# Graph attention beside a selective scan: the running sum's rescaling done by ScalarE, scan products made for two halves at once

### What is the reference?

```python
# graph attention: per edge, softmax over the edges of one target, 4 heads of 64
exp_e = jnp.exp(e - jnp.max(e))
denom = jax.ops.segment_sum(exp_e, tgt, num_segments=n)
attn = exp_e / (denom[tgt] + 1e-16)
agg = jax.ops.segment_sum(proj[src] * attn[:, :, None], tgt, num_segments=n)
...
# scan: 256 channels, 16 states, 3125 steps
dA = jnp.exp(dt[:, :, None] * A)
dBx = (dt * xc)[:, :, None] * Bm[:, None, :]
def step(h, t):
    dA_t, dBx_t, C_t = t
    h = dA_t * h + dBx_t
    return (h, h @ C_t)
_, y = lax.scan(step, jnp.zeros((xc.shape[1], D_STATE), xs.dtype), (dA, dBx, Cm))
```

### Which lines change?

In the joint block (`scales_by_act=True`), the running sum's rescaling is no longer one VectorE operation at the group's start, but four ScalarE copies, one per head, placed in ScalarE's program behind the weighing of the group's second column (u = 1); they wait until all columns of the group before are added. The first layer's sum keeps VectorE's operation. In the scan, `fill` and `see` work on both halves m of a state at once, 1024 columns instead of twice 512, with the row of B or C broadcast over the halves. VectorE's order was fill, scan, see in each unit; it is now fill, scan in the unit of the first half, and scan, see in that of the second. Scans, decays and TensorE's sums stay one per unit. A path by which GpSimd could have made feeds, unused before, is gone.

```diff
+        if u == 1 and self.scales_by_act:
+            act.wait_ge(self.adds, g * GROUP)
+            act.wait_ge(self.first_run, 2)
+            for h in range(HEADS):
+                cells = slice(h * (HD + 1), (h + 1) * (HD + 1))
+                ins = act.activation(self.scaled[:, cells], self.run[:, (g - 1) % self.RUNS, GROUP - 1, cells], ACT.Copy, scale=self.weight[:, g % 2, h, 0:1])
+            ins.then_inc(self.scales, 1)
         if u == (3 if g + 2 < GROUPS else GROUP - 1) and g + 1 < GROUPS:
             self.power(act, g + 1)
...
             v.wait_ge(self.exped, g + 1)
             v.wait_ge(self.adds, g * GROUP)
-            v.tensor_tensor(heads(self.scaled[:]), heads(self.run[:, (g - 1) % self.RUNS, GROUP - 1, 0:HSUM]),
-                            self.weight[:, g % 2, :, 0].unsqueeze(2).to_broadcast([P, HEADS, HD + 1]), ALU.mult).then_inc(self.scales, 1)
+            if not self.scales_by_act:
+                v.tensor_tensor(heads(self.scaled[:]), heads(self.run[:, (g - 1) % self.RUNS, GROUP - 1, 0:HSUM]),
+                                self.weight[:, g % 2, :, 0].unsqueeze(2).to_broadcast([P, HEADS, HD + 1]), ALU.mult).then_inc(self.scales, 1)
...
-            v.wait_ge(self.feeds[m], i // KT + 1)
+            v.wait_ge(self.feeds, i // KT + 1)
             if i >= self.DEEP:
-                v.wait_ge(self.seens, i - self.DEEP + 1)
+                v.wait_ge(self.seens, (i - self.DEEP) // KT + 1)
...
-            if i >= self.DEEP:
-                v.wait_ge(self.scans, i - self.DEEP + 1)
-            v.tensor_tensor(self.feed[:, i % self.DEEP, 0:W], self.U[:, self.slot(c), m, 0:W], self.rows[:, n % self.SLOTS, 0, 0:W], ALU.mult).then_inc(self.feeds[m], 1)
...
-            v.tensor_tensor(self.seen[:, i % self.DEEP, 0:W], self.state[:, i % self.DEEP, 0:W], self.rows[:, n % self.SLOTS, 1, 0:W], ALU.mult).then_inc(self.seens, 1)
+            if n >= 2:
+                v.wait_ge(self.scans, (n - 1) * KT)
+            v.tensor_tensor(pair(self.feed, n, W), self.U[:, self.slot(c), :, 0:W], both(n, 0, W), ALU.mult).then_inc(self.feeds, 1)
+
+        def see(n):
+            W = self.cols(self.units[n * KT][0])
+            v.wait_ge(self.scans, (n + 1) * KT)
+            v.wait_ge(self.c_in[n % self.SLOTS], 16 * (n // self.SLOTS + 1))
+            if n >= 2:
+                v.wait_ge(self.sums, (n - 1) * KT)
+            v.tensor_tensor(pair(self.seen, n, W), pair(self.state, n, W), both(n, 1, W), ALU.mult).then_inc(self.seens, 1)
...
         fill(0)
-        fill(1)
         scan(0)
         for i, (c, s, m) in enumerate(self.units):
-            if i + 2 < len(self.units):
-                fill(i + 2)
-            if i + 1 < len(self.units):
+            if m == 0:
+                if i // KT + 1 < SPANS * STATES:
+                    fill(i // KT + 1)
                 scan(i + 1)
-            if c and s == 0 and m == 0:
-                finish(c - 1)
-            see(i)
+            else:
+                if i + 1 < len(self.units):
+                    scan(i + 1)
+                if c and s == 0:
+                    finish(c - 1)
+                see(i // KT)
             yield
...
-    summed = Sum(st, C, D, ed, banks[0:3], RING, shares)
+    summed = Sum(st, C, D, ed, banks[0:3], RING, shares, scales_by_act=True)
```

More of the change, by code:

```diff
@@ L505, with __init__ @@
     RUNS, TOPS = 2, 4
-    def __init__(self, st, C, D, ed, banks, ring, shares):
+    def __init__(self, st, C, D, ed, banks, ring, shares, scales_by_act=False):
+        self.scales_by_act = scales_by_act
         self.C, self.D, self.ed, self.RING, self.st, self.shares = C, D, ed, ring, st, shares
@@ L987 @@
     SLOTS, DEEP = 4, 4
-    POOL_FEEDS = ()
     SMALL = 1.0 / 64
@@ L1022, in __init__ @@
          self.omade, self.oout) = (sem(n) for n in names)
-        self.feeds = [sem(f"feeds{m}") for m in range(KT)]
+        self.feeds = sem("feeds")
         self.units = [(c, s, m) for c in range(SPANS) for s in range(STATES) for m in range(KT)]
@@ L1042, in load_bc @@
         if n >= self.SLOTS:
-            for m in range(KT):
-                sp.wait_ge(self.feeds[m], n - self.SLOTS + 1)
+            sp.wait_ge(self.feeds, n - self.SLOTS + 1)
         sp.dma_start(self.rows[:, n % self.SLOTS, 0, 0:self.cols(c)], self.D["bc"][s, at].partition_broadcast(P)).then_inc(self.b_in[n % self.SLOTS], 16)
         if n >= self.SLOTS:
-            sp.wait_ge(self.seens, (n - self.SLOTS + 1) * KT)
+            sp.wait_ge(self.seens, n - self.SLOTS + 1)
         sp.dma_start(self.rows[:, n % self.SLOTS, 1, 0:self.cols(c)], self.D["bc"][s + STATES, at].partition_broadcast(P)).then_inc(self.c_in[n % self.SLOTS], 16)
@@ L1189, in pe @@
                 out_tile(4 * (c - 1) + (s - 2) // 3)
-            pe.wait_ge(self.seens, i + 1)
+            pe.wait_ge(self.seens, i // KT + 1)
             pe.matmul(self.y_ps[m][:, 0:W], C["ident"][:], self.seen[:, i % self.DEEP, 0:W], start=False, stop=s == STATES - 1).then_inc(self.sums, 1)
@@ L1293, in gpsimd @@
         for i, (c, s, m) in enumerate(self.units):
[L1294 to L1298, removed]
-                if i >= self.DEEP:
-                    pool.wait_ge(self.scans, i - self.DEEP + 1)
-                pool.tensor_tensor(self.feed[:, i % self.DEEP, 0:W], self.U[:, self.slot(c), m, 0:W], self.rows[:, n % self.SLOTS, 0, 0:W], ALU.mult).then_inc(self.feeds[m], 1)
             yield
@@ L1368, in scan, with fill @@
             v.tensor_tensor_scan(self.state[:, i % self.DEEP, 0:W], self.decay[m][:, 0:W], self.feed[:, i % self.DEEP, 0:W], start, ALU.mult, ALU.add).then_inc(self.scans, 1)
[L1370 to L1374, removed]
+        pair = lambda a, n, W: a[:, n * KT % self.DEEP:n * KT % self.DEEP + KT, 0:W]
+        both = lambda n, which, W: self.rows[:, n % self.SLOTS, which:which + 1, 0:W].to_broadcast([P, KT, W])
+        def fill(n):
+            c, s, _ = self.units[n * KT]
+            W = self.cols(c)
             if s == 0:
```

### What did one profiled run look like?

One profiled execution on the slowest core, in us unless ns is written; L12 is line 12 of the kernel. 1 busy time (PEld: TensorE's weight loads), 2 busy tenths in 40 slices (PEclk: granted clock), 3 DMA queues, 4 the chain that ended last, 5 costly groups with the idle time before them and its releaser, 6 DMA issues. The chain is left out here.

```text
span 3000.8 us, 25822 instructions
## 1 busy us (share of the span) xinstructions
PE 1670.2 (56%) x5813; PEld 929.1 (31%) x5813; DVE 1943.2 (65%) x4098; ACT 1350.3 (45%) x4256; POOL 1074.4 (36%) x1042
## 2 busy tenths in 40 slices
PE   4200000002896717651666666664027999999998
PEld 4200000001674602220121222223014555556556
DVE  7978687777673517887999999996664331331321
ACT  3079788861220204453666666673134232333333
POOL 1767777733000367766444444443020000000000
PEclk9555555555896858875566656656568999999999
DMA  4256766642000456557676667664152000000000
GB/s 124 64 179 235 234 222 211 221 162 53 1 0 17 147 140 211 195 196 256 190 234 217 220 206 230 190 189 142 64 179 88 1 7 8 1 7 8 1 8 8
DMA packets 175991, 379.99 MB, mean 127 GB/s; under 512 B 36102, under 2 KB 94117, under 8 KB 162406
## 3 DMA queue, kind: packets, MB, share of 16 engines
q1 hardware_dynamic: 129446, 252.51, 24.6%
q0 software_dynamic: 46400, 125.94, 14.7%
HBM read 224.11 MB, written 154.24 MB: 126 GB/s over the span
## 5 line engine op out<-in xcount | busy, mean ns | idle before, releaser
L551 POOL DMA_INDIRECT later_got<-table_d,src_idx x416 | 478.6, 1150 | 402.1 <-ACT later_bank L572 253.4
L1191 PE MATMUL later_bank<-later_arena,ident 128*128 128x512 f32 (+1 forms) x448 | 370.9, 930 | 213.1 <-DVE later_arena L1390 213.0
L551 POOL DMA_INDIRECT first_got<-table_d,src_idx x416 | 403.2, 969 | 185.2 <-issue 120.3
L572 ACT ACTIVATE first_bank<-first_got,first_weight 128x65 f32<-128x65 f32 x1648 | 401.8, 299 | 72.9 <-DVE first_run L649 72.6
L2394 DVE SCALAR_TENSOR_TENSOR X<-tail_y_ps,tail_share,X 128x256 f32<-128x256 f32 x200 | 83.5, 477 | 345.8 <-PE tail_y_ps L2158 345.8
L572 ACT ACTIVATE later_bank<-later_got,later_weight 128x65 f32<-128x65 f32 x1216 | 306.2, 299 | 1.9 <-DVE later_run L649 1.9
L2247 ACT ACTIVATE tail_h<-tail_p,tail_shift,tail_scale 128x512 f32<-128x512 f32 (+1 forms) x224 | 151.6, 727 | 341.2 <-PE tail_p L2139 230.0
L1191 PEld LDWEIGHTS later_bank<-later_arena,ident 128*128 128x128 f32 x448 | 105.9, 287 | 460.0 <-DVE later_arena L1390 448.8
L1262 ACT ACTIVATE later_bank<-later_DT,later_a 128x512 f32<-128x512 f32 (+1 forms) x224 | 144.2, 644 | 225.8 <-DVE later_arena L1368 219.3
L1368 DVE TENSOR_TENSOR_SCAN later_arena<-later_bank,later_end,later_arena 128x512 f32<-128x512 f32 (+1 forms) x192 | 219.0, 1141 | 0.2 <-issue 0.2
L649 DVE SCALAR_TENSOR_TENSOR first_run<-first_run,same_prev,first_bank 128x260 f32<-128x260 f32 x360 | 171.8, 477 | 40.2 <-ACT first_bank L572 37.9
(11 more groups left out here) (439 smaller groups left out, 3261.5 us busy)
## 6 DMA issues: line engine op xcount, KB each, us to landing
sums_d<-first_run SPq DMA_DIRECT2D x52, 1056.0 KB, 4.5
sums_d<-later_run SPq DMA_DIRECT2D x52, 1056.0 KB, 5.2
later_rows<-bc_d SPq DMA_DIRECT2D x192, 256.0 KB, 4.8
first_got<-table_d,src_idx POOLq DMA_INDIRECT x416, 3.0
later_got<-table_d,src_idx POOLq DMA_INDIRECT x416
expert_w<-in_L_ffn_W SPq DMA_DIRECT2D x2, 2048.0 KB, 11.2
table_d<-first_out_rows SPq DMA_DIRECT2D x25, 132.0 KB, 1.7
table_d<-begin_out_rows SPq DMA_DIRECT2D x25, 132.0 KB, 2.0
```

What stands on the lines that cost most here:

```text
L551: pool.indirect_dma_start(self.got[:, slot, u, :], None, self.D["table"], bass.IndirectOffsetOnAxis(self.C["src_idx"][:, col:col + 1], 0)) ...
L572: ins = act.activation(self.lanes[n % self.LANES][:, cells], self.got[:, g % self.RING, u, cells], ACT.Copy, scale=self.weight[:, g % 2, h ...
L1191: pe.matmul(self.y_ps[m][:, 0:W], C["ident"][:], self.seen[:, i % self.DEEP, 0:W], start=False, stop=s == STATES - 1).then_inc(self.sums, 1)
```

### How long did it take before?

| | us |
| --- | --- |
| time, median of 3 | 3005.75 (3005.4 to 3007.87) |
| the profiled execution: time, span | 3002.5, 3000.8 |
| busy over the whole span: VectorE | 1943.2 (65%) |
| ScalarE | 1350.3 (45%) |
| TensorE matmul | 1670.2 (56%) |
| GpSimd | 1074.4 (36%) |
| the joint block's rescaling on VectorE, first and last start | 1118.8, 2036.3 |

### What was predicted before the run?

VectorE was taken to bound the kernel in the 34 groups beside the scan, busy 74.57 of 75 us. Pairing -13, rescaling -17 and waits +33 made +3 us: 3007 us, range 2988 to 3023.

### Did it help?

The edit cost 0.9% of the run time.

The kernel after takes 3033.78 us (median of 4, 3031.24 to 3034.56) against 3005.65 us (median of 4, 3005.4 to 3007.87): 28.1 us slower, a ratio of 1.009 with a 95% interval of 1.0073 to 1.0108. The span of the profiled execution is 3032.0 us.

A forecast was written before the change was run, and what follows sets the result against it.

The forecast's parts named there:

- The pairs: Scan's fills and products: merging halves saves 0.06 us for each of 2 x 112 merged products, 13 us less.
- VectorE's rescaling taken away: Group starts beside the scan: VectorE's copy holds it 0.51 us; removing 34 of them gives 17 us.
- The waits beside the scan: VectorE waits for ScalarE's late copies at the first adds of 16 of 34 groups, about 33 us in sum.
- the prediction's 1.6 and 2.8 us: VectorE's wait at a group's first add, by the unit's parity: with a merged product to do meanwhile, or nothing.
- a unit further: In the groups beside the scan other than the 16 of 34, ScalarE is a unit further; no wait counted.
- the prediction's rule: Group starts beside the scan: wait of 1.6 or 2.8 us, half a microsecond less where an add lies between.
- The first 18 groups: VectorE has idle time and multiplies its own columns meanwhile; effect put at nothing, less 2 us.
- The sum: Whole kernel: -13 - 17 + 33 = +3 us; 3007 us predicted, no clear change.
- The prediction's way to be slower: All 16 waits 2.8 us, ScalarE held for adds delays first 18 groups 0.5 us each: +24 us, 3030 us.

### Why was the prediction wrong?

The kernel became 28.1 us slower (3005.65 to 3033.78 us) because ScalarE's four rescaling copies, placed behind its weighing of a group's second column, come too late for VectorE, which cannot start the group without them. (The edges' values are summed column by column, eight columns to a group: ScalarE weighs a column, VectorE adds it. Beside that runs a scan in units; for each, ScalarE makes a decay from which VectorE's scan of up to 512 nodes is computed.) VectorE stands still 97 us for the copies in all. Measured again beside the other runs, the kernel before took 3003.81 us. With the pairing alone the kernel took 2991.68 us, with the rescaling on ScalarE alone 3038.76 us; with the whole change but the copies one place earlier in ScalarE's program, behind the first column, 2988.31 us. So the loss comes not from the pairs, and from the copies' place rather than their length: one place earlier, the same copies no longer make a loss, though some waits for them stay (12.5 us from group 19 on).

- **The pairs: right.** The prediction took 13 us off for merging two products of 512 columns into one of 1024, 0.06 us a time, with no new wait. Alone they brought 12.1 us by the medians (3003.81 to 2991.68) and 12.9 us in the scan's part of the trace. The Trainium skill ("VectorE: DVE Perf Modes", section on the TRN2 errata) says that a large tile pays the latency between instructions once and many small ones each time; it also gives (N+151)/0.96 ns for an fp32 tensor_tensor add of N elements. The trace agrees with both, for products: 0.68 and 1.22 us where that formula gives 0.69 and 1.22. But what a merge saves is less than twice 0.68 less 1.22 us, 0.14 us, as the next operation starts 0.07 to 0.09 us before a record ends. From start to start, on average, a product ahead of the scan takes 0.602 us before and a merged one 1.136 with the pairs alone, a product behind the scan 0.584 and 1.117: 0.07 and 0.05 us saved.
- **VectorE's rescaling taken away: right in size.** The prediction took 0.51 us off for each of 34 groups. With the copies moved one place ahead, the part from the first add of group 18 to that of the last group took 3.4 us less (621.92 us) than with VectorE's own rescaling (625.27 us). By 33 rescalings of 0.51 us, 16.8 us, less the 12.5 us of waits for ScalarE that stayed there, it would be 4.3 us.
- **The waits beside the scan: right in kind, too small.** The prediction saw that the copies stand behind a decay that itself waits for VectorE's last scan, and counted 33 us in 16 of 34 groups. They came to 51.5 us in 28 of 34. Fourteen of the 16 groups agree in the main, 33.3 us measured where the prediction's 1.6 and 2.8 us, less half a microsecond where an add lies between, give 29.5. (By its own terms, an add 2.65 us after the scan and a product of 1.15 us, these waits would be 1.5 and 2.65 us. Where no add lay between they measured 1.8 to 2.05 and 3.0 us; the 0.23 us from the end of the copies to the add are not in its 2.65 us.) It failed on the others. It held ScalarE to be "a unit further" in 18 groups; twelve of those waited all the same, ten of them, 9.2 us in all, ahead of the last four groups. One is the first group beside the scan, with 2.5 us; five waited 0.3 to 0.4 us each. The other four, 5.1 us, are groups where no unit is due behind the third column, so that ScalarE has no decay to make between the first two columns. There both the first and the second column are weighed behind the decay, and the copies come after eight others:

```profile
1452.50 0.69 ACT L1269 ACTIVATE later_bank<-later_DT,later_a 128x512 f32<-128x512 f32 x1 [2.13 <-DVE later_arena L1367]
...
1453.22 1.98 ACT L573 ACTIVATE later_bank<-later_got,later_weight 128x65 f32<-128x65 f32 x8
...
1455.14 1.05 ACT L580 ACTIVATE later_scaled<-later_run,later_weight 128x65 f32<-128x65 f32 x4
...
1456.42 0.48 DVE L658 SCALAR_TENSOR_TENSOR later_run<-later_scaled,same_prev,later_bank 128x260 f32<-128x260 f32 x1 [1.32 <-ACT later_scaled L580]
```

  In the last four groups a unit has only 128 nodes, so that VectorE has little to do meanwhile, while ScalarE is full: in the 35 us from 2025 us on ScalarE is busy 32.84 us and VectorE 25.57. Each of these groups waits 2.1 to 2.35 us, 9.0 us in all, where the prediction's rule gives 2.7.
- **The first 18 groups: wrong.** Beside the scan's preparation, the prediction put the waits at nothing, less 2 us, since VectorE has idle time there and multiplies its own columns meanwhile. These groups took 12.0 us longer than with the pairs alone (289.80 against 277.81). VectorE waited 45.6 us there for the copies, partly in place of 21.3 us that it had waited ahead of first adds for the first column's weighing. Its product of its own columns takes 1.78 us; behind one such product it still waited 9.99 us. VectorE's idle time on average said nothing of its idle time at this place: ScalarE's program has the scan's preparation steps between the two columns, and those wait for TensorE. In one group the first add came 5.64 us after the weighing of the first column began, where it had come 1.15 us after it. With ScalarE rescaling in these 18 groups alone the kernel took 2998.66 us, 7.0 us more than with VectorE rescaling in all groups. With the copies one place earlier in all groups, the first 18 took only 3.4 us more than with the pairs alone (281.18 us). ScalarE was held for VectorE's adds in the first 18 groups, 38.1 us at seven of them, but that is not the main loss: with the copies one place earlier it was held longer, 43.9 us.
- **The sum.** The prediction had +3 us, and 2 us less for the first 18 groups. The waits beside the scan were 18.5 us more than that, and the first 18 groups 14 us more (12.0 longer in place of 2 shorter), which makes 33.5; 28.1 us was measured. Of the difference, 2.5 us are counted twice: the wait ahead of group 18's first add lies in both parts. Another 4.5 us are other waits that fell away beside the scan. Between the first adds of groups 18 and 51, VectorE waited 10.1 us with the pairs alone (5.1 for gathered rows, 3.3 for weighed columns, 1.7 for TensorE's sums ahead of the product with the gate), and besides the copies 5.6 us with the whole change (3.2, 2.4 and none). The last 2 us were not followed up. The prediction's way to be slower, 3030 us, came near by luck. It had 45 us beside the scan, as 16 waits of 2.8 us, where 28 waits of 0.3 to 3.0 us made 51.5; and it had 9 us in the first 18 groups, from ScalarE held for the adds, where the late copies made it 12.0.

The Trainium skill ("ScalarE: Activation LUTs", Rules for kernel authors) advises multiplications for VectorE rather than ScalarE, with a figure for bf16. The durations agree in fp32 too, 0.42 us on VectorE against 1.05 us for ScalarE's four copies; yet with the copies one place earlier ScalarE's version took 2988.31 us, 3.4 us under the pairs alone (whose runs end at 2990.0 to 2993.89, these at 2986.32 to 2991.93), so here the longer operation on the less busy engine does not lose; whether it gains is not shown by so small a difference.

### What carries over to other kernels?

When work moves to an engine with idle time, look up where in that engine's program it lands and what each instruction ahead of it waits for: ScalarE worked its program off in order here and passed those waits on to VectorE, 97 us of them. Put what another engine waits for ahead of what only serves later steps, and check every phase of the loop that way, those with idle time too. A gain that comes from removing work from the bounding engine shrinks when that engine gets waits (here the pairs' 12.1 us to 5.0), so price two changes that touch the same engine together.

### What did the runs show of the hardware?

A round from VectorE to ScalarE and back with four copies of 65 columns cost VectorE 1.33 us where it had no other work: the copies begin 0.04 us after the add ends (1794.87 to 1794.91), take 1.07 us, and VectorE's next add begins 0.23 us after they end. Four copies with a median record of 0.334 us take 1.05 us together in most groups; so each begins about 0.24 us after the one before (1.05 less 0.334, over three). The Trainium skill ("ScalarE: Activation LUTs", Rules for kernel authors) budgets some 0.3 us for an activation whose bias is a pointer operand and 0.83 ns for each element, 0.35 us for 65 elements by that estimate; one copy's record, with its scale as the pointer operand, agrees; four in a row take less than four times that.
